# Unread TensorE products while the first gates are made, and first-layer gates in nine VectorE steps

## The edit

The gates of `F0` are made in nine VectorE steps. Both largest logits are found at once, copied into an eight-wide tile whose other places hold 3e38 (`g_top`), and replaced in the logits by -3e38; comparing the logits with the result gives the mask of the two chosen experts. The exponentials are masked, summed and divided by their sum. The power of 0.5 on GpSimd now takes the whole 128x16 tile instead of 128x4, and writes the gates directly, so `xe` waits for GpSimd's signal. In the first item, `piece_lo(1)` moves from behind step 2 to behind step 5, and the split of weight piece 3 moves from before the first item's units to its step 1. TensorE issues products whose result nothing reads, on a 128x256 bf16 tile filled with 0.5, into bank 7: 20 before the first transpose, 8 behind it, 30 behind units 0 and 1 ahead of the transpose of `xe`, and 8 behind that transpose.

```diff
@@ -212,12 +212,12 @@
 
 
 GATE_ACT = {("F0", "F0"): 12, ("F0", "F1"): 12, ("F1", "F1"): 11, ("A0", "F0"): 18, ("A1", "F1"): 17}
-GATE_SQRT = {("F0", "F0"): 13, ("A0", "F0"): 20}
+GATE_SQRT = {("F0", "F0"): 13, ("A0", "F0"): 19}
 GATE_DVE = {
-    ("F0", "F0"): {11: (1, 2), 12: (3, 4, 5, 6, 7, 8, 9, 10), 13: (11, 12, 13, 14), 14: (15, 16, 17)},
+    ("F0", "F0"): {11: (1, 2), 12: (3, 4, 5), 13: (6, 7, 8, 9)},
     ("F0", "F1"): {11: (1, 2), 12: (3, 4), 13: (5, 6, 7, 8), 14: (9, 10, 11), 15: (12, 13, 14)},
     ("F1", "F1"): {11: (1, 2, 3), 12: (4, 5, 6, 7), 13: (8, 9, 10, 11), 14: (12, 13, 14)},
-    ("A0", "F0"): {17: (1, 2), 18: (3, 4, 5), 19: (6, 7, 8, 9, 10), 20: (11, 12, 13, 14), 21: (15, 16, 17)},
+    ("A0", "F0"): {17: (1, 2), 18: (3, 4, 5), 19: (6, 7, 8, 9)},
     ("A1", "F1"): {17: (1, 2, 3, 4), 18: (5, 6, 7, 8), 19: (9, 10, 11), 20: (12, 13, 14)},
 }
 
...
@@ -311,7 +311,9 @@
         mv = place("mv", [P, BT, 2], F32)
         var = place("var", [P, BT], F32)
         rstd = place("rstd", [P, BT], F32)
-        phalf = place("phalf", [P, 2 * BT], F32)
+        phalf = place("phalf", [P, BT * E0], F32)
+        g_top = place("g_top", [P, BT, 8], F32)
+        warm = place("warm", [P, N], BF16)
         nhalf = place("nhalf", [P, BT], F32)
 
         gate = place("gate", [P, 2, BT, E0], F32)
...
@@ -410,6 +410,7 @@
         dma_out = sem("dma_out")
 
         consts_made = sem("consts_made")
+        warm_made = sem("warm_made")
         router_split = sem("router_split")
         w_hi = sem("w_hi")
         w_hi_by_act = sem("w_hi_by_act")
...
@@ -515,7 +516,7 @@
             return t[:].rearrange("p c k -> p (c k)")
 
 
-        P0 = add_pieces(w0_in, flat(w0hi), flat(w0lo), UP0, lambda n: (0, 0, -1 if n < STAGES else 3 * n - 10))
+        P0 = add_pieces(w0_in, flat(w0hi), flat(w0lo), UP0, lambda n: (0, 0, -1 if n < 3 else max(1, 3 * n - 10)))
         PA0 = add_pieces(wqkv_in, wqkv_hi[:], wqkv_lo[:], even(3 * HEADS * DH0), lambda n: (0, 1, 3 + 3 * n))
         P1 = add_pieces(w1_in, flat(w1hi), flat(w1lo), even(NC1 * 256),
                         lambda n: (2, (3 + 5 * n // 2) // NU0, (3 + 5 * n // 2) % NU0))
@@ -608,14 +609,14 @@
 
             def sqrt_of(ph, it):
 
-                pool.wait_ge(gate_dve.sem, gate_dve.at(ph, it, 10))
-                nc.gpsimd.tensor_tensor(g_sq[:].rearrange("p t k -> p (t k)"), g_w[:].rearrange("p t k -> p (t k)"),
+                pool.wait_ge(gate_dve.sem, gate_dve.at(ph, it, gate_dve.per["F0"]))
+                nc.gpsimd.tensor_tensor(gate[:, it].rearrange("p t e -> p (t e)"), g_w[:].rearrange("p t e -> p (t e)"),
                                         phalf[:], ALU.pow).then_inc(gate_sqrt.sem, 1)
 
             def gated_x(ph, it, q):
 
                 if q == 0:
-                    pool.wait_ge(gate_dve.sem, gate_dve.at(ph, it, gate_dve.per["F0"]))
+                    pool.wait_ge(gate_sqrt.sem, gate_sqrt.at(ph, it, 1))
 
                 if xe_turned.past(ph, it, q - 1):
                     pool.wait_ge(xe_turned.sem, xe_turned.at(ph, it, q - 1))
@@ -727,7 +728,7 @@
 
             def gated_x(ph, it, q):
 
-                act.wait_ge(gate_dve.sem, gate_dve.at(ph, it, gate_dve.per["F0"]))
+                act.wait_ge(gate_sqrt.sem, gate_sqrt.at(ph, it, 1))
 
                 if xe_turned.past(ph, it, q - 1):
                     act.wait_ge(xe_turned.sem, xe_turned.at(ph, it, q - 1))
@@ -1004,53 +1005,35 @@
                 if k == 1:
                     dve.wait_ge(logits.sem, logits.at(ph, it, 1))
                 elif k == 3:
+                    dve.wait_ge(warm_made, 2)
+                elif k == 6:
                     dve.wait_ge(gate_exp.sem, gate_exp.at(ph, it, 1))
-                elif k == 15:
-                    dve.wait_ge(gate_sqrt.sem, gate_sqrt.at(ph, it, 1))
                 if step.past(ph, it, k - 1):
                     dve.wait_ge(step.sem, step.at(ph, it, k - 1))
                 lg = bank[MISC][:, 0:BT * 2 * E0].rearrange("p (t s e) -> p t e s", t=BT, s=2)
-                top, total, inv, den, denc, dinv = (g_s[:, i, :] for i in range(6))
+                den, inv = g_s[:, 0, :], g_s[:, 1, :]
                 if k == 1:
                     nc.vector.tensor_reduce(g_l[:], lg, AX_X, ALU.add).then_inc(logits_read.sem, 1)
                     dve.wait_ge(logits_read.sem, logits_read.at(ph, it, 1))
-                    ins = nc.vector.tensor_reduce(top, g_l[:], AX_X, ALU.max)
+                    for j in range(BT):
+                        ins = nc.vector.max(g_mx[:, j, :], g_l[:, j, :])
                 elif k == 2:
-                    ins = nc.vector.tensor_tensor(g_e[:], g_l[:], bc(top, E0), ALU.subtract)
+                    ins = nc.vector.tensor_tensor(g_e[:], g_l[:], bc(g_mx[:, :, 0], E0), ALU.subtract)
                 elif k == 3:
-                    ins = nc.vector.tensor_reduce(total, g_x[:], AX_X, ALU.add)
+                    ins = nc.vector.tensor_copy(g_top[:, :, 0:2], g_mx[:, :, 0:2])
                 elif k == 4:
-                    ins = nc.vector.reciprocal(inv, total)
+                    for j in range(BT):
+                        ins = nc.vector.match_replace(g_rep[:, j, :], g_top[:, j, :], g_l[:, j, :], -3e38)
                 elif k == 5:
-                    ins = nc.vector.tensor_tensor(g_p[:], g_x[:], bc(inv, E0), ALU.mult)
+                    ins = nc.vector.tensor_tensor(g_m[:], g_l[:], g_rep[:], ALU.not_equal)
                 elif k == 6:
-                    for j in range(BT):
-                        ins = nc.vector.max(g_mx[:, j, :], g_p[:, j, :])
+                    ins = nc.vector.tensor_tensor(g_p[:], g_x[:], g_m[:], ALU.mult)
                 elif k == 7:
-                    ins = nc.vector.tensor_tensor(den, g_mx[:, :, 0], g_mx[:, :, 1], ALU.add)
+                    ins = nc.vector.tensor_reduce(den, g_p[:], AX_X, ALU.add)
                 elif k == 8:
-                    ins = nc.vector.tensor_scalar(denc, den, 1e-9, None, ALU.max)
+                    ins = nc.vector.reciprocal(inv, den)
                 elif k == 9:
-                    ins = nc.vector.reciprocal(dinv, denc)
-                elif k == 10:
-                    ins = nc.vector.tensor_tensor(g_w[:], g_mx[:, :, 0:2], bc(dinv, 2), ALU.mult)
-                elif k == 11:
-                    for j in range(BT):
-                        ins = nc.vector.max_index(g_ix[:, j, :], g_mx[:, j, :], g_p[:, j, :])
-                elif k == 12:
-                    ins = nc.vector.tensor_copy(g_if[:], g_ix[:, :, 0:2])
-                elif k == 13:
-                    ins = nc.vector.tensor_tensor(g_m[:, 0], iota8.unsqueeze(1).broadcast_to([P, BT, E0]),
-                                                  bc(g_if[:, :, 0], E0), ALU.is_equal)
-                elif k == 14:
-                    ins = nc.vector.tensor_tensor(g_m[:, 1], iota8.unsqueeze(1).broadcast_to([P, BT, E0]),
-                                                  bc(g_if[:, :, 1], E0), ALU.is_equal)
-                elif k == 15:
-                    ins = nc.vector.tensor_tensor(g_m[:, 2], g_m[:, 0], bc(g_sq[:, :, 0], E0), ALU.mult)
-                elif k == 16:
-                    ins = nc.vector.tensor_tensor(g_m[:, 3], g_m[:, 1], bc(g_sq[:, :, 1], E0), ALU.mult)
-                elif k == 17:
-                    ins = nc.vector.tensor_tensor(gate[:, it], g_m[:, 2], g_m[:, 3], ALU.add)
+                    ins = nc.vector.tensor_tensor(g_w[:], g_p[:], bc(inv, E0), ALU.mult)
                 ins.then_inc(step.sem, 1)
 
             def gate1(ph, it, k):
@@ -1259,6 +1242,8 @@
                                 qk_of(ph, item, i)
                     gates_of(ph, nxt, u)
 
+            nc.vector.memset(warm[:], 0.5).then_inc(warm_made, 1)
+            nc.vector.memset(g_top[:], 3e38).then_inc(warm_made, 1)
             for step in range(3):
                 stats_of(0, 0, step)
             xn_of(0, 0)
@@ -1274,10 +1259,9 @@
             piece_lo(0)
             for k in range(1, gate_dve.per["F0"] + 1):
                 gate0(0, 0, k)
-                if k == 2:
+                if k == 5:
                     piece_lo(1)
             piece_lo(2)
-            piece_lo(3)
             for ph, kind in enumerate(PHASES):
                 for it in range(BATCHES):
                     if kind == "F0":
@@ -1294,6 +1278,11 @@
                 nc.tensor.matmul(o, whi, vhi, start=start, stop=False)
                 nc.tensor.matmul(o, whi, vlo, start=False, stop=False)
                 return nc.tensor.matmul(o, wlo, vhi, start=False, stop=stop)
+
+            def keep_warm(n):
+
+                for _ in range(n):
+                    nc.tensor.matmul(bank[7][:, 0:N], warm[:, 0:P], warm[:], start=True, stop=True)
 
             def turn_xn(ph, it, b):
                 pe.wait_ge(xn_ready.sem, xn_ready.at(ph, it, 1))
@@ -1480,7 +1469,9 @@
                         turn_xe(ph, it, TURN_XE[c])
                     if (ph, it, c) == (0, 0, 1):
 
+                        keep_warm(30)
```

(10 more changed lines are left out.)

## The program it belongs to

```python
def _L0_ffn_ref(x, router_w, w_fc, w_proj, shared_fc, shared_proj):   # TOP_K = 2, E = 8, d_ff = 512
    logits = flat @ router_w.T
    probs = softmax(logits, axis=-1)
    topk_p, topk_i = top_k(probs, TOP_K)
    topk_w = topk_p / maximum(topk_p.sum(-1, keepdims=True), 1e-09)
    combine = zeros((T, E)).at[arange(T)[:, None], topk_i].add(topk_w)
    for e in range(E):
        out = out + _mlp(flat, w_fc[e], w_proj[e]) * combine[:, e:e + 1]
    out = out + _mlp(flat, shared_fc, shared_proj)     # _mlp: square(relu(x @ w_fc.T)) @ w_proj.T
...
x = x + 0.5 * _L0_ffn_ref(_layernorm(x), ...)
x = x + _L0_attn_ref(_layernorm(x), ...)
x = x + 0.5 * _L0_ffn_ref(_layernorm(x), ...)
x = x + 0.5 * _L1_ffn_ref(_layernorm(x), ...)          # 64 experts, 8 of them used
x = x + _L1_attn_ref(_layernorm(x), ...)
x = x + 0.5 * _L1_ffn_ref(_layernorm(x), ...)
```

## The kernel as it stood

| quantity | value |
|---|---|
| time, median of 3 runs | 404.6 us (404.28 to 405.01) |
| time of the profiled execution | 404.75 us |
| its span, slowest core (core 4) | 403.0 us (others from 398.8) |
| TensorE products busy | 366.4 us, 91% |
| VectorE / ScalarE / GpSimd busy | 232.1 / 289.0 / 145.9 us |
| share of the chain that ended last | PE 70%, DVE 15%, ACT 6%, issue 5%, POOL 3%, DMA 1% |
| 40 slices of PE busy, in tenths | 2499999999999988999999898899799989798996 |
| DMA busy, the same slices | 7982014000000000342001000000000000000000 |
| relu and square of an `F0` unit on ScalarE (L757, L765) | 0.60 and 0.63 us |

### One profiled run, no edit

One profiled execution on the slowest core, in us unless ns is written; L12 is line 12 of the kernel. 1 busy time (PEld: TensorE's weight loads), 2 busy tenths in 40 slices (PEclk: granted clock), 3 DMA queues, 4 the chain that ended last, 5 costly groups with the idle time before them and its releaser, 6 DMA issues.

```text
span 403.0 us, 8122 instructions; the slowest of 8 cores (398.8 to 403.0 us)
## 1 busy us (share of the span) xinstructions
PE 366.4 (91%) x2724; PEld 319.0 (79%) x2724; DVE 232.1 (58%) x805; ACT 289.0 (72%) x699; POOL 145.9 (36%) x246
## 2 busy tenths in 40 slices
PE   2499999999999988999999898899799989798996
PEld 2399999986776668999998898899576656797996
DVE  4733234037646754364455887846868665878753
ACT  3488888768776557988887576676869775686773
POOL 2620412015434442360300453254657650244153
PEclk9999999999999999999999998999789989999999
DMA  7982014000000000342001000000000000000000
GB/s 177 314 222 64 2 39 112 6 2 1 2 2 2 1 2 10 109 116 82 20 2 28 0 2 0 2 1 2 1 3 2 2 0 2 0 2 1 15 2 13
DMA packets 8139, 13.77 MB, mean 34 GB/s; under 512 B 1345, under 2 KB 4418, under 8 KB 8098
## 3 DMA queue, kind: packets, MB, share of 16 engines
q1 hardware_dynamic: 8098, 13.26, 11.4%
HBM read 12.99 MB, written 0.26 MB: 33 GB/s over the span
## 4 chain that ended last, share of the span: by engine, by line
PE 70%; DVE 15%; ACT 6%; issue 5%; POOL 3%; DMA 1%; DVEq 0%; ACTq 0%; POOLq 0%
PE bank L1404 15%; PE bank L1294 12%; PE bank L1295 10%; PE bank L1296 10%; PE bank L1634 4%; DVE h_f L1169 4%; PE bank L1657 3%; PE bank L1600 3%; PE bank L1505 2%; PE bank L1623 2%; PE bank L1341 2%; DVE hlo L1123 2%; PE bank L1625 2%; DVE masked L1198 2%; DVE xn L980 2%
## 5 line engine op out<-in xcount | busy, mean ns | idle before, releaser
L757 ACT ACTIVATE r_f<-bank 128x512 f32<-128x512 f32 (+1 forms) x140 | 82.0, 586 | 20.6 <-PE bank L1296 19.5
L1404 PE MATMUL bank<-h,w0d 128*128 128x256 f32 x288 | 74.1, 379 | 0.4 <-ACT acc_sb L711 0.4
L773 ACT ACTIVATE hhi<-h_f 128x512 fp32r<-128x512 f32 (+1 forms) x68 | 42.1, 618 | 35.1 <-DVE h_f L1169 34.3
L863 ACT ACTIVATE probs<-masked,negmax 128x128 f32<-128x128 f32 (+1 forms) x128 | 53.5, 421 | 19.1 <-DVE negmax L1198 18.6
L684 POOL TENSOR_SCALAR probs<-probs,rsums 128x128 f32<-128x128 f32 (+1 forms) x128 | 51.2, 413 | 43.4 <-DVE rsums L1212 43.0
L1169 DVE TENSOR_TENSOR h_f<-bank,r_f 128x512 f32<-128x512 f32 x64 | 43.9, 689 | 34.9 <-PE bank L1505 31.8
L1198 DVE CUSTOM_DVE_ANT_0 masked<-bank,consts 128x128 f32<-128x128 f32 (+1 forms) x128 | 36.0, 319 | 46.8 <-PE bank L1625 46.5
L633 POOL TENSOR_TENSOR hlo<-h_f,hhi 128x512 fp32r<-128x512 f32 x32 | 42.0, 1316 | 50.5 <-ACT hhi L773 50.5
L1404 PEld LDWEIGHTS bank<-h,w0d 128*128 128x128 f32 x288 | 49.2, 189 | 4.7 <-ACT h L765 0.8
L607 POOL TENSOR_TENSOR rstd<-var,nhalf 128x2 f32<-128x2 f32 x12 | 10.6, 880 | 112.7 <-DVE var L975 112.7
L1294 PE MATMUL bank<-xehi,w0hi 128*128 128x256 f32 x128 | 46.9, 366 | 2.9 <-DVE xelo L1116 2.9
(11 more groups left out here) (158 smaller groups left out, 887.1 us busy)
## 6 DMA issues: line engine op xcount, KB each, us to landing
stage<-in_w SPq DMA_DIRECT2D x16, 384.0 KB, 3.5
w0d<-in_w0d SPq DMA_DIRECT2D x6, 384.0 KB, 6.7
stage<-in_wqkv SPq DMA_DIRECT2D x4, 384.0 KB, 9.1
wout<-in_wout SPq DMA_DIRECT2D x1, 512.0 KB, 6.6
sel<-in_sel SPq DMA_DIRECT2D x1, 384.0 KB, 11.0
stage<-in_wa SPq DMA_DIRECT2D x1, 384.0 KB, 5.0
x<-in_x SPq DMA_DIRECT2D x2, 128.0 KB, 4.9
stage<-in_w SPq DMA_DIRECT2D x1, 256.0 KB, 4.2
```

The costliest lines, as they stand in the source:

```text
L757: nc.scalar.activation(r_f[:, g % RR, 0:n], bank[g % UPB][:, 0:n], func).then_inc(act_made.by(g), 1)
L773: nc.scalar.activation(hhi[:, g % RING, 0:n], h_f[:, g % HR, 0:n], ACT.Copy).then_inc(hi_made.by(g), 1)
L863: ins = nc.scalar.activation(dst, src, ACT.Exp, bias=negmax[:, u % PR, t:t + 1], scale=-1.0, accum_out=sums[:, u % PR, t:t + 1])
L1404: mm = nc.tensor.matmul(acc_of(it), w0d[:, ch, :], h0[:, s % RING, cols], start=start, stop=stop)
```

## Measured

The edit hardly moved the run time (-0.49%).

The changed kernel takes 403.01 us (median of 21 runs) against 404.6 us before; the ratio is 0.9951 with a 95% interval of 0.9938 to 0.9963, or 2.0 us less (404.6 x 0.0049). The ratio leaves out the executions in which one die ran at a lower clock (four of the 21 after, two of the 21 before), so it gives more than the difference of the medians, 1.6 us. 401.4 was forecast, in a range of 399.6 to 403.8.

The account below looks back on a forecast made before the run. The prediction took the first 26 us as bound by the chain through the first gates, not TensorE's work. It summed 0.7 + 0.7 + 2.8 - 1.0 to 3.2 us: 404.6 becomes 401.4, 8 times in 10 between 399.6 and 403.8.

Parts of the forecast that it names:

- The gates: Chain from first gates to transpose of `xe`: power starts near 12.0, ends near 14.9; transpose 0.3 to 1 us earlier.
- The transpose: First transpose of `xe`: 0.7 us saved if the unread products have the clock high by then.
- The products: 24 products and one transpose group, from 19.12 to 25.2 us: about 2.8 us saved by the high clock.
- The deduction: 1 us taken off because ScalarE, at 1.23 us a unit and `xe` besides, can't follow at once.
- The three terms: Savings in the first 26 us: earlier transpose 0.7, its faster clock 0.7, products 2.8 less 1.0 for ScalarE; 3.2 us.
- The step that failed: After the first 26 us TensorE is nearly always busy, so savings ahead should reach the end almost whole.
- The way to slower: Clock low when the 30 products start: 6.4 us, transpose 2.4 us late, time near 407; slower by over 0.2%: 0.07.

Follow-up runs that it names:

- the one with the narrow power: The changed kernel with GpSimd's power over the first 4 of 16 columns, the other gates a constant 0.5; 401.69 us, ratio 0.9921 against the kernel before.

## Afterwards

### Why the prediction was right, and what it missed

The main cause of the 2.0 us is TensorE's clock in the first 25 us, kept high by the unread products and by an expert input (`xe`) that comes early enough for it to stay so. It won most of the 3.3 us gained there; the new gates alone, without unread products, gained 0.6. By the times another 1.9 us would have reached the end had the new tiles not pushed the operands of the feed-forward products 608 bytes up: with the tiles moved behind all others the changed kernel took 401.09 us, 3.9 us less than before, against 2.0.

403.0 us lies within the forecast range of 399.6 to 403.8, but 401.4 was the forecast: 3.2 us were forecast and 2.0 came. The early gain, 3.3 us, is close to the forecast in part by luck, since misses in its terms cancelled.

**The gates.** The prediction let the power start near 12.0 us, last 2.9, extrapolated from two widths, and `xe` take 1.3 behind it. On core 3 the power started at 11.07 and lasted 3.57, ending at 14.64 where 14.9 was forecast, and GpSimd's part of `xe` took 0.72. The first transpose came 0.8 us earlier (medians 16.72 and 15.94) where 0.7 was put in the sum, so three misses nearly cancelled.

- The start was 1.4 us earlier by the medians (12.77 and 11.36), not 0.55. The prediction counted VectorE steps, on the one core where the power followed the last of them at once. On the seven others the power had waited for GpSimd's own split of weight piece 3, and the change moves that split away: with the new gates and no unread products the power's input was ready at 11.62 us against 11.70, but the power started at 11.70 against 12.77. The other 0.3 us came with the unread products, as transposes and router products ahead ran at the high clock. The VectorE split `piece_lo(1)`, which the prediction added to the chain, had stood in it before too: it ran at 9.63 us ahead of the third step, and runs at 9.61 now.
- The extrapolated 2.9 us was the right price, 2.91 in the next item. The 0.65 us more come from the 0.95 us split that VectorE starts as soon as the gates are done, 0.16 us ahead of the power.

With the new gates alone the kernel gained 1.0 us by the times and 0.6 by the trace.

**The transpose.** It was to give 0.7 us by the clock. It took 0.44 us instead of 1.13, but only 0.3 us arrived: from its start to the first product on `xe` it had been 2.62 us and became 2.30 (medians). ScalarE's other work stands in the way now. Its queue holds, in this order, the scaling of `xe`, relu and square of unit 1, and the split into `xehi`. On core 3 it reached `xe` only at 14.67 us, having idled 3.64 us for the gates, and the relu and square of unit 1, which could have been done in that idle time (their products ended near 11.3 us), ended at 16.50 us, 0.5 us after the transpose. By the Trainium skill, "TensorE: Matmul & The Clock Gate", section "Architectural detail: the array is 16× 32×32", ScalarE takes its instructions strictly first in, first out. The trace agrees: relu and square begin 0.6 us behind the start of `xe`, not 3.4 us ahead of it.

**The products.** The 24 products and one transpose group were to give 2.8 us, less 1 us for a ScalarE that can't follow. By the medians the first product on `xe` and the first second-layer product lay 5.60 us apart before (19.34 and 24.94) and 3.36 after (18.24 and 21.60): 2.2 us, not 1.8. The deduction had no counterpart: from the first product on `xe` to 45 us TensorE was idle on none of the eight cores, before or after. The 2.8 us was read from core 4, where the stretch was the longest, 6.04 us; on the seven others it was 4.70 to 5.87. The three terms sum to 3.3 us, where 3.2 was forecast: the transpose gave 0.4 less, the products 0.4 more. The low level is 1.2 GHz (256 columns in 0.21 us) and the high one near 2.4 (0.12), though the granted clock in the profile reads 1.00 in both stretches of the kernel before; the clock has to be read there from the products' distances.

**The step that failed.** It was that what is saved ahead should reach the end almost whole. It reached the end to the extent of 2.0 of 3.3 us. The order of work didn't take it back: with 608 bytes of padding as the only edit, the kernel before took 1.6 us longer (ratio 1.0040, 1.0026 to 1.0054), and with the changed kernel's tiles out of the way the lead held at 3.6 us through 248 us. The products on `hlo` took 281 ns instead of 276 and those on `xelo` 281 instead of 279, while those on `xtlo`, whose tile hadn't moved, stayed at 282 to 283. Per core there are 128 products on `xelo` and 132 on `hlo`, and as many on the high parts against the low weights. In the first-layer phases TensorE has next to no idle time to hide them in. The `place` lines stood in the diff; the prediction gave them no term.

**The way to slower.** It was that the clock is low when the 30 products start. It happened on two of the eight cores: on core 6 they took 5.11 us instead of 3.45 and held the transpose up with no idle time ahead of it:

```profile
11.51 5.11 PE L1285 MATMUL bank<-warm 128*128 128x256 bf16 x30
16.45 0.60 PE L1330 MATMUL bank<-consts,xe 128*128 128x128 f32 x4
```

That cost 0.5 us on this core against the median transpose at 15.94, not 2.4 us on all: the clock came back while they ran (granted clock 0.66 between 10 and 15 us, 1.00 behind it). The other side of the same weakness showed with the unread products on the gates of before: they gained 1.4 us where 2.2 to 3 had been expected, as the clock fell on six cores in or behind the idle time that followed the 30.

**What stays open.** Why the place matters. A push of 640 bytes, which begins on a multiple of 64 as before, left the time at 402.32 us (ratio 0.9957) and `hlo` at 281 ns, so the offset of 32 bytes is not the cause for the second layer. For the first layer it may be a good part: in the first and third phase the lead fell by 0.27 us with 640 bytes and by 0.65 with 608. Which of the moved tiles matters, and which distance between which two, wasn't tried. Nor was the moved split of weight piece 3 by itself, though the traces show the power waiting for it.

### What to carry to other kernels

Put new tiles behind all existing ones when a tuned kernel is changed, and compare the durations of untouched groups in both traces: a few ns on a group of hundreds is a cost of the change too. Unread products pay only when the real work resumes before the clock falls again, so the chain that they bridge and their number are one setting; an earlier `xe` made them worth more here, and a still earlier one made 30 of them too many. Read a chain of waits on more than one core: here seven of eight had another last wait ahead of the power than the core that was read. On a queue that waits for a slow chain, look for work behind the wait that was ready ahead of it.

### What the hardware showed that had not been expected

- GpSimd's power took 0.71 us for 128x2 (0.87 in one place), 1.02 for 128x4 and 2.91 for 128x16 where VectorE ran no split of a weight piece beside it: 0.16 us for each column more. Where such a split of 0.95 us had just started, it took 0.6 to 0.65 us longer at each width (1.34, 1.67 and 3.56), in every such case of the changed kernel and of the one with the narrow power. The Trainium skill, "GPSIMD Engine Reference", section "3.1 Elementwise — side-by-side cycle accounting", gives about 2.6 cycles an element for a `tensor_tensor` add and counts with 1.2 GHz, from which 12 more columns are an estimate of 0.03 us; the trace has 1.89 us for the power, so the power is far dearer than that add.
- Products that read an operand from tiles moved by 608 or 640 bytes took 2 to 5 ns longer of 276 to 279, and the whole kernel 0.4% longer with 608 and no other edit.
- The clock went to the high level at 4.4 to 7.2 us, during the 20 products or up to 1.6 us behind them, where it was 24 to 25 us on seven of eight cores before. It stayed high through an idle time of about 3 us on two cores of the kernel with the unread products alone, and fell in or behind one of 2.2 to 3.7 us on the six others. In the changed kernel it fell on two cores at 10.6 and 11.5 us, with no idle time longer than 1.44 us since the first unread product.
